# Smaller sample tiles: 16 samples with all 32 k in each, six gathers a tile, and a reordered start

**Profile.** The page is one execution under the profiler, slowest core; times in us unless marked ns, Lnnn a source line. Parts: engine busy times, 40 slices in busy tenths (PEclk is TensorE's granted clock), DMA queues, the critical chain, the costliest instruction groups (busy, mean ns, idle before and its releaser), DMA issues.

```text
span 892.2 us, 10214 instructions
## 1 busy us (share of the span) xinstructions
PE 850.7 (95%) x3054; PEld 569.1 (64%) x3054; DVE 817.2 (92%) x716; ACT 616.7 (69%) x769; POOL 777.2 (87%) x445
## 2 busy tenths in 40 slices
PE   0598999999999999999999999999999999999999
PEld 0365666666667666666666666666666666666664
DVE  2668999999999999999999999999999999999990
ACT  1356777767777777777677777768677776777752
POOL 6799999999998998999899899989989997877751
PEclk9799999999999999999999999999999999999999
DMA  4857777666666675765556667665675666556100
GB/s 156 217 131 194 197 192 208 183 182 187 168 155 157 167 190 153 184 186 158 153 153 184 177 164 189 162 159 157 167 189 159 179 179 161 147 153 178 51 3 0
DMA packets 93626, 143.32 MB, mean 161 GB/s; under 512 B 26225, under 2 KB 29553, under 8 KB 93122
## 3 DMA queue, kind: packets, MB, share of 16 engines
q1 hardware_dynamic: 86914, 138.59, 57.7%
q0 software_dynamic: 6144, 3.16, 2.2%
q10 hardware_dynamic: 512, 0.92, 0.4%
HBM read 135.28 MB, written 10.49 MB: 163 GB/s over the span
## 4 chain that ended last, share of the span: by engine, by line
POOL 38%; PE 35%; DVE 13%; issue 5%; ACT 4%; DMA 4%; SPq 1%; ACTq 0%; DVEq 0%
POOL prod_lo L427 28%; PE acc L483 13%; POOL rows L420 9%; PE acc L505 7%; PE acc L494 6%; PE acc L495 6%; DVE prod L638 6%; DVE pprod L629 3%; DVE prod_lo L643 3%; ACT prod_hi L701 2%; DMA right_sb<-x_mix 1%; DMA x_mix<-x_dram 1%; ACT right L693 1%; PE right L545 1%; DVE h_in L595 1%
## 5 line engine op out<-in xcount | busy, mean ns | idle before, releaser
L427 POOL TENSOR_TENSOR prod_lo<-prod,prod_hi 128x1024 fp32r<-128x1024 f32 x247 | 590.3, 2403 | 57.5 <-ACT prod_hi L701 54.7
L638 DVE TENSOR_TENSOR prod<-right,left 128x1024 f32<-128x1024 f32 x416 | 490.1, 1216 | 26.7 <-ACT right L693 17.5
L483 PE MATMUL acc<-prod,w_full 128*128 128x512 f32 x676 | 320.1, 596 | 1.2 <-ACT z L724 1.2
L494 PE MATMUL acc<-prod_hi,w_hi 128*128 128x512 f32 x750 | 305.0, 407 | 15.1 <-ACT prod_hi L701 13.2
L701 ACT CAST prod_hi<-prod 128x1024 fp32r<-128x1024 f32 x247 | 260.1, 1053 | 60.2 <-DVE prod L638 59.6
L505 PE MATMUL acc<-prod_lo,w_hi 128*128 128x512 f32 x750 | 298.2, 479 | 2.6 <-POOL prod_lo L427 2.5
L495 PE MATMUL acc<-prod_hi,w_lo 128*128 128x512 f32 x750 | 295.0, 393 | 0.0
L420 POOL DMA_INDIRECT rows<-in_tables,idx x192 | 186.2, 970 | 37.3 <-issue 32.8
L505 PEld LDWEIGHTS acc<-prod_lo,w_hi 128*128 128x128 f32 x750 | 139.7, 189 | 101.2 <-issue 72.3
L483 PEld LDWEIGHTS acc<-prod,w_full 128*128 128x128 f32 x676 | 128.3, 190 | 97.7 <-issue 82.3
L494 PEld LDWEIGHTS acc<-prod_hi,w_hi 128*128 128x128 f32 x750 | 141.4, 189 | 56.1 <-issue 16.3
(11 more groups left out here) (39 smaller groups left out, 89.6 us busy)
## 6 DMA issues: line engine op xcount, KB each, us to landing
left<-x_dram SPq DMA_DIRECT2D x190, 256.0 KB, 5.0
right_sb<-y_dram SPq DMA_DIRECT2D x128, 256.0 KB, 4.0
right_sb<-x_dram SPq DMA_DIRECT2D x95, 256.0 KB, 4.5
left<-x_dram SPq DMA_DIRECT2D x96, 80.0 KB
right_sb<-x_mix SPq DMA_DIRECT2D x96, 80.0 KB
y_dram<-y SPq DMA_DIRECT2D x31, 128.0 KB, 2.3
rows<-in_tables,idx POOLq DMA_INDIRECT x192, 3.8
x_dram<-x_sb SPq DMA_DIRECT2D x32, 96.0 KB, 1.8
```

Of the source, the lines that this page charges most:

```text
L427: nc.gpsimd.tensor_tensor(prod_lo[:, n % SPLIT_RING], prod[:, RING_NO[s, j] % RING], prod_hi[:, n % SPLIT_RING].bitcast(F32), ALU.subtract) \
L483: last = nc.tensor.matmul(acc, w_full[:, 2 * n + e, :], prod[:, RING_NO[s, j] % RING, e, :], start=(j in (0, NP0) and e == 0), stop=(final ...
L494: nc.tensor.matmul(acc, w_hi[:, 2 * w + e, :], hi, start=(j in (0, NP0) and e == 0), stop=False)
L638: nc.vector.tensor_tensor(prod[:, n % RING], r, two, ALU.mult).then_inc(multiplied, 1)
```

**Timings so far.**

| what | value |
|---|---|
| median of 3 runs | 893.01 us |
| the profiled run itself | 894.02 us |
| its span in the trace | 892.2 us |
| TensorE busy | 850.7 us (95%) |
| VectorE busy | 817.2 us (92%) |
| GpSimd busy | 777.2 us (87%) |
| ScalarE busy | 616.7 us (69%) |
| indirect DMAs issued by GpSimd | 192, 970 ns each |
| one TensorE record of a split product, at 40.87 us and at 47.14 us | 0.43 and 0.23 us |
| a plain (kind N) product | two records; a pair has four |
| write of x_sb to x_dram, issue to landing | 1.8 us |

**Computes.**

```python
# B=512 samples, F=48 features, K=32, C=128; layer 0 gives 64 maps onward and 64 out
e = stack([tbl_f[ids[:, f]] for f in range(48)], axis=1)          # 512 x 48 x 32
x0 = transpose(e, (0, 2, 1)); xk = x0
for i, (W, b) in enumerate(((W0, b0), (W1, b1))):
    cross = einsum('bkf,bkg->bkfg', x0, xk).reshape(B, K, F * fv)  # fv = 48, then 64
    z = relu(einsum('bkc,cd->bkd', cross, W) + b)
    if i != 1: xk, direct = split(z, 2, axis=2)
    else: direct = z
    results.append(direct)
h = concatenate([concatenate(results, axis=2).sum(axis=1), dense_ctx], axis=1)
h = relu(h @ W_top1 + b_top1); h = relu(h @ W_top2 + b_top2); y = h @ W_top3
```

**Change tried.** A tile is now 16 samples with all 32 k; eight groups of 16 partitions replace four of 32, and each tile has six gathers of its own. Four tiles (24 gathers) are fetched ahead, as 24 were before, and `rows` has six buffers of six. The halving of doubled weights is no longer done on the chip: the second of the two weights is laid as zero where a product stands alone, so two multiplications and one load fall away. The last layer 0 pair of tile 0 (0, 4) is of kind N. The copies and stores of tile 1 and the weights' high parts change places in the lists of ScalarE and TensorE, and right operands 3 and 2 of tile 0 are taken after the high parts of pairs 0 and 2. Of the products without use, 16 come between the transposes of tiles 0 and 1, and four ahead of each pair of tile 0 after the first (24 in one place before).

```diff
+
+HURRY = NP0 - 1
+assert KIND[RELIEF] == KIND[HURRY] == "P"
 
 
 def kind(s, j):
-    return "N" if j == RELIEF and s % 3 == 2 and s < RELIEF_UNTIL else KIND[j]
+    if j == RELIEF and s % 3 == 2 and s < RELIEF_UNTIL or j == HURRY and s == 0:
+        return "N"
+    return KIND[j]
 
...
 SPLIT = [j for j in range(NP) if KIND[j] != "N"]
-NATIVE = [j for j in range(NP) if KIND[j] == "N" or j == RELIEF]
+NATIVE = [j for j in range(NP) if KIND[j] == "N" or j in (RELIEF, HURRY)]
...
-PART = 32
-QUARTERS = P // PART
-GATHERS = F // QUARTERS
-PARTS = B // PART
-KT = COLS // PART
-
-HALF = KT // 2
+PART = COLS // K
+GROUPS = P // PART
+GATHERS = F // GROUPS
+
+HALF = K // 2
 XROWS = GATHERS * HALF
-GATHER_BUFS = 3
-GATHERED_FIRST = 2
+GATHER_BUFS = 6
+GATHERED_FIRST = 4
 
 LOW_LAG = 2
 DVE_LATE = 2
...
-WARM = 24
+WARM, WARM_MORE = 16, 4
...
         def save_x(queue, t):
-            queue.dma_start(x_dram[t % LEFTS].rearrange("(q j) (k c) -> (j k) q c", q=QUARTERS, k=HALF),
+            queue.dma_start(x_dram[t % LEFTS].rearrange("(q j) (k c) -> (j k) q c", q=GROUPS, k=HALF),
                             x_sb[:].rearrange("p q h s -> p q (h s)")).then_inc(x_saved, 16)
...
-            sp.dma_start(factors[:], factors_c).then_inc(factors_in, 16)
...
             sp.wait_ge(x_saved, 16)
             put_right_x(sp, 0, 0)
             put_left(sp, 0, 1)
-            sp.wait_ge(x_stored, 2)
-            save_x(sp, 1)
             put_left(sp, 0, 3)
             double_x(sp, 0)
...
                 if j == 0 and n >= GATHER_BUFS:
-                    pool.wait_ge(transposed, 2 * (n - GATHER_BUFS) + 2)
+                    pool.wait_ge(transposed, n - GATHER_BUFS + 1)
...
-                pe.wait_ge(gathered[t // 2], 16 * GATHERS)
+                pe.wait_ge(gathered[t], 16 * GATHERS)
...
-                flat = rows[:, t // 2 % GATHER_BUFS].rearrange("p j k -> p (j k)")
+                flat = rows[:, t % GATHER_BUFS].rearrange("p j k -> p (j k)")
                 for h in range(2):
                     last = nc.tensor.transpose(right[0:XROWS, ROWS_BANK, h * P:(h + 1) * P],
-                                               flat[:, t % 2 * 2 + h::K // HALF], ident[:])
+                                               flat[:, h::2], ident[:])
                 last.then_inc(transposed, 1)
 
...
+            def without_use(times):
+
+                for n in range(times):
+                    nc.tensor.matmul(acc1[:], w_hi[:, 0, :], w_hi[:, 0:COLS // C, :].rearrange("p n c -> p (n c)"),
+                                     start=True, stop=True)
+
             transpose(0)
+            pe.wait_ge(w_his, 1)
+            without_use(WARM)
             transpose(1)
-
-            pe.wait_ge(w_his, 1)
-            for n in range(WARM):
-                nc.tensor.matmul(acc1[:], w_hi[:, N0S, :], w_hi[:, N0S:N0S + COLS // C, :].rearrange("p n c -> p (n c)"),
-                                 start=True, stop=True)
-            pe.wait_ge(w_sum, 4)
-            pe.wait_ge(w_his, 2)
-            pe.wait_ge(w_los, 2)
-            pe.wait_ge(w1_in, 32)
+            pe.wait_ge(w_sum, 2)
+            pe.wait_ge(w_los, 1)
             for n in range((TILES + 1) * NP + LOW_LAG):
                 s, j = divmod(n, NP)
                 for t in (s + 1, s + 2):
                     if 2 <= t < TILES and rows_place(t) == (s, j):
                         transpose(t)
                 if present(s, j):
+                    if s == 0 and j:
+                        without_use(WARM_MORE)
+                    if (s, j) == (1, NP0):
+                        pe.wait_ge(w_his, 2)
+                        pe.wait_ge(w_los, 2)
+                        pe.wait_ge(w1_in, 32)
                     if kind(s, j) == "N":
                         contract_plain(s, j)
                     else:
...
             dve.wait_ge(gathered[0], 16 * GATHERS)
             dve.wait_ge(w0_in, 32)
-            dve.wait_ge(factors_in, 16)
             nc.vector.tensor_tensor(w0_s[:, 0], w0_s[:, 0], w0_s[:, 1], ALU.add).then_inc(w_sum, 1)
-            nc.vector.tensor_tensor(w0_n[:, 0], w0_n[:, 0], w0_n[:, 1], ALU.add).then_inc(w_sum, 1)
-            dve.wait_ge(w_sum, 2)
-            nc.vector.tensor_tensor(w0_s[:, 0], w0_s[:, 0], by_factor(N0N, N0S), ALU.mult).then_inc(w_sum, 1)
-            nc.vector.tensor_tensor(w_full[:, 0:N0N], w0_n[:, 0], by_factor(0, N0N), ALU.mult).then_inc(w_sum, 1)
+            nc.vector.tensor_tensor(w_full[:, 0:N0N], w0_n[:, 0], w0_n[:, 1], ALU.add).then_inc(w_sum, 1)
             dve.wait_ge(w_his, 1)
-            nc.vector.tensor_tensor(w_lo[:, N0S:], w1_s, w_hi[:, N0S:].bitcast(F32), ALU.subtract).then_inc(w_los, 1)
-            dve.wait_ge(w_his, 2)
             nc.vector.tensor_tensor(w_lo[:, 0:N0S], w0_s[:, 0], w_hi[:, 0:N0S].bitcast(F32), ALU.subtract) \
                 .then_inc(w_los, 1)
+            dve.wait_ge(w_his, 2)
+            nc.vector.tensor_tensor(w_lo[:, N0S:], w1_s, w_hi[:, N0S:].bitcast(F32), ALU.subtract).then_inc(w_los, 1)
 
             def sum_over_k(src, pair, dst):
-                return nc.vector.tensor_reduce(dst[:, pair * PART:(pair + 1) * PART],
-                                               src.rearrange("p t (b k) -> p b t k", b=PART), AX.XY, ALU.add)
+                return nc.vector.tensor_reduce(dst[:, 2 * pair * PART:2 * (pair + 1) * PART],
+                                               src.rearrange("p t (b k) -> p (t b) k", k=K), AX.X, ALU.add)
 
             def sum0(pair):
                 dve.wait_ge(y_direct, 2 * pair + 2)
 
         @block.scalar
         def _(act):
-            act.wait_ge(w1_in, 32)
-            nc.scalar.copy(w_hi[:, N0S:], w1_s).then_inc(w_his, 1)
-            act.wait_ge(bias_in, 16 * 2)
...
             take_x(0)
-            take_x(1)
+            act.wait_ge(w_sum, 1)
+            nc.scalar.copy(w_hi[:, 0:N0S], w0_s[:, 0]).then_inc(w_his, 1)
             act.wait_ge(x_saved, 16)
             put_left(act, 0, 0)
             put_right_x(act, 0, 1)
             put_left(act, 0, 2)
-            act.wait_ge(w_sum, 3)
-            nc.scalar.copy(w_hi[:, 0:N0S], w0_s[:, 0]).then_inc(w_his, 1)
-            for g in (0, 1, 3, 2):
-                take_right(0, g)
+            act.wait_ge(w1_in, 32)
+            nc.scalar.copy(w_hi[:, N0S:], w1_s).then_inc(w_his, 1)
+            act.wait_ge(bias_in, 16 * 2)
+            take_right(0, 0)
+            take_right(0, 1)
+            take_x(1)
+            act.wait_ge(x_stored, 2)
+            save_x(act, 1)
             for n in range((TILES + 1) * NP):
                 s, j = divmod(n, NP)
+                if (s, j) == (0, 3):
+                    take_right(0, 3)
+                    take_right(0, 2)
                 if present(s, j) and kind(s, j) != "N":
```

In `layer0_weights`, the host lays the zeros:

```diff
-                f, g = mix_features(p)[:2]
+                f, g, d = mix_features(p)
+                alone = d in (0, U // 2)
             else:
                 f, g = U * (slot - 1) + p % U, V * b + p // U
+                alone = slot - 1 == 2 * b and p // U < U
             laid[p, 0, n] = w[f, g]
-            laid[p, 1, n] = w[g, f]
+            if not alone:
+                laid[p, 1, n] = w[g, f]
```

More of the change, by code:

```diff
@@ L47 @@
 RELIEF, RELIEF_UNTIL = NP - 1, TILES - 4
-assert KIND[RELIEF] == "P"
+HURRY = NP0 - 1
+assert KIND[RELIEF] == KIND[HURRY] == "P"
 def kind(s, j):
-    return "N" if j == RELIEF and s % 3 == 2 and s < RELIEF_UNTIL else KIND[j]
+    if j == RELIEF and s % 3 == 2 and s < RELIEF_UNTIL or j == HURRY and s == 0:
+        return "N"
+    return KIND[j]
 SPLIT = [j for j in range(NP) if KIND[j] != "N"]
-NATIVE = [j for j in range(NP) if KIND[j] == "N" or j == RELIEF]
+NATIVE = [j for j in range(NP) if KIND[j] == "N" or j in (RELIEF, HURRY)]
 PLAIN_FIRST = NATIVE + SPLIT
@@ L112, in gathers_of_step @@
 def gathers_of_step(s):
-    todo = [(n, j) for n in range(GATHERED_FIRST, PARTS) for j in range(GATHERS)]
+    todo = [(n, j) for n in range(GATHERED_FIRST, TILES) for j in range(GATHERS)]
     done = [min(len(todo), 2 * x if x < 2 else 6 * x + 2) for x in (s, s + 1)]
@@ L155, in build @@
 def build(nc, ids, bases, dense, table, w0_plain, w0_split, w1_plain, w1_split, b0, b1, wt1, bt1, wt2, bt2, wt3,
-          factors_c, out):
+          out):
     with ExitStack() as ctx:
@@ L168, in build @@
         N1N, N1S = (2 * sum(1 for j in kinds if j >= NP0) for kinds in (NATIVE, SPLIT))
-        factors = sb("factors", [P, 2 * NP0], F32)
-        idx = sb("idx", [P, PARTS * GATHERS], I32)
-        idx_base = sb("idx_base", [P, PARTS * GATHERS], I32)
+        idx = sb("idx", [P, TILES * GATHERS], I32)
+        idx_base = sb("idx_base", [P, TILES * GATHERS], I32)
         rows = sb("rows", [P, GATHER_BUFS, GATHERS, K], F32)
         ident = sb("ident", [P, P], F32)
-        x_sb = sb("x_sb", [XROWS, QUARTERS, 2, PART], F32)
+        x_sb = sb("x_sb", [XROWS, GROUPS, 2, PART], F32)
         left = sb("left", [P, LEFTS * SLOTS, COLS], F32)
@@ L202, in build @@
```

(46 more changed lines are left out.)

**Predicted.** TensorE, busy 269.37 of 270 us from 130 us on, was taken to bound the kernel, so only the start could move: 893.0 less 3 to 6, likeliest 4.5, gave 888.5 us, between 885 and 892.

**Outcome.** Run time stayed within half a per cent, down by 0.31%.

| | before | after |
|---|---|---|
| median | 893.07 us (8 runs, 892.9 to 893.79) | 890.53 us (8 runs, 889.38 to 891.59) |
| ratio, 95% interval | | 0.9969 [0.996, 0.9979] |
| the profiled run itself, its span | 894.02, 892.2 us | 890.01, 888.2 us |
| TensorE, VectorE, GpSimd, ScalarE busy | 850.7, 817.2, 777.2, 616.7 us | 856.1, 815.9, 773.5, 619.4 us |

The account below looks back on a forecast made before the run.

Parts of the forecast that it names:

- the cap: Start of tile 0: GpSimd issues 24 gathers, the last at 35.84 us, before its first low part, possible only near 39.
- The early start: Tile 0's chain begins after six gathers, six slots of about 1.25 us earlier: 7.5 us.
- The idle time: TensorE, before tile 0's first low part, stands idle some 4 us and its clock falls, as before (0.59 mean).
- if the clock stays up: Tile 0's relu: 6 us gained in this case, against 3 us with the start near 47 instead of 50.12.
- that nothing is taken back: Tiles 1 and 2: operands come some 5 to 7 us earlier and don't take back the gain at tile 0's relu.
- TensorE's work per tile stays the same: From 130 us on: TensorE bounds the kernel with unchanged work per tile, so only the start moves, shifting the end equally.

**Why the forecast held in its range and missed in its size.**

888.5 us was forecast, between 885 and 892, and faster. Measured were 890.53 us against 893.07: 2.5 us gained where 4.5 had been the likeliest. The range held; of the steps behind it, some came true and some did not.

**The main cause of the outcome.** Tile 0 is contracted earlier: its copy of x comes 6.0 us earlier (15.49 instead of 21.47 us), as it waits for six gathers and not for twelve, and its first high part no longer waits for right operands 3 and 2. So TensorE starts at 27.7 instead of 40.1 us, and tile 0's relu came at 43.8 instead of 50.1. With tile 0 made to wait for twelve gathers again, the kernel took 894.44 us; with the two right operands taken first again, 892.92; with both, 898.11, 4.7 us above the kernel before beside it (893.38). So these two parts carry the gain (3.6 and 2.1 us alone, 7.3 together), and they also pay for what the rest of the change costs.

**What was right: the cap.** It was said that GpSimd's list of 24 gathers holds back its first low part, and with it the gain. In the trace 12.4 us of earlier start became 6.3 at the relu, and the first low part followed the last gather at 35.2 us. With 18 gathers ahead of it instead of 24 it came at 27.9 and the kernel took 887.70 us, 3.1 us less. Behind this limit lay another, TensorE's own list: the low part came 7.3 us earlier there and the relu only 2.7.

**The early start was over-sized by 1.5 us.** Six gathers less were taken as six slots, 7.5 us. The sixth gather was issued at 10.7 us and its rows were there at 14.7, four microseconds later, where the twelfth had taken 2.4. While it ran the DMA share was 0.51 (the last weights landed at 13.4 us), and 0.08 while the twelfth ran before. That these loads delayed it was not tested.

**The idle time was over-sized, and the clock held up, in part by luck.** Some 4 us of idle time at a falling clock were expected ahead of the first low part, and the relu 3 us earlier, or 6 if the clock stays up. The idle time was 2.07 us in the trace, one reason being that the gathers ended 1.6 us earlier than before, with fewer slow issues among them. The granted clock, which had been 0.50 (1.2 GHz) from 26 to 32 us, was 1.00 (2.4 GHz) from 33 to 35 and from 36 to 42 us, and the relu gained 6.3 us. Not every run has this luck. A kernel with the very same start, changed only in how z is written later on, had its gathers end 0.9 us later: it was idle for 2.97 us, its clock fell to a mean of 0.78 from 36 to 42 us, and its relu gained 3.8 us. The products without use work against the idle time, and at their full price: without the sixteen inside tile 0 the idle time was 4.9 us, the clock 0.50 from 36 to 42 us, and the kernel took 890.84 us, the same. "The default state is throttled, and activity releases the throttle", says the Trainium skill (TensorE: Matmul & The Clock Gate, section "What's actually happening"). The trace agrees: a product's record took 0.43 us behind an idle stretch, at a clock of 0.50, and 0.23 us after a busy one, at 1.00.

**The step that failed: that nothing is taken back.** It was said that TensorE's work per tile stays the same and that the later tiles keep what the relu gains. Of 6.3 us at the relu of tile 0, 5.1 were left at tile 1 and 4.0 at the end.

The first 1.2 us went into the store of y of tile 0, which took 4.45 us instead of 2.98, less what the load behind it gave back (3.21 instead of 3.43). The store's time goes with what else the DMAs do while it runs, in all eight traces: 2.3 us at a DMA share of 0.25 to 0.39, 2.9 to 3.0 at 0.42 to 0.53, 4.45 at 0.66 and 5.2 at 0.72 to 0.78. From the relu of tile 0 to that of tile 1 it took 15.5, 15.6 to 15.7, 16.8 and 17.4 to 17.6 us, in the same order. No run changed this alone. Where the relu of tile 0 came later, at 46.30 us from the same start, the store took 2.28 us and the lead at tile 1 was still 3.9 us: so a lead won by luck at tile 0 is partly lost here.

The other 1.3 us melted away at 47 ns a tile, where nothing had been expected. Two places hold it. One follows from a longer instruction: ScalarE's write of z took 1.23 us instead of 1.18, as its elements now stand 128 bytes apart instead of 64, and right behind it comes the high part that TensorE waits for at pair 4. A step takes 40 ns more there and 29 less at a wait for GpSimd further on; if the two are set against each other, some 11 ns of the 47 are left. That this write reaches TensorE is shown: with z written straight it took 0.69 us, the distance between TensorE's products at pair 4, which had grown from 226 to 272 ns, was 227 again, and the period of a tile fell by 25 ns; the kernel took 889.64 us. The other place is larger: 34 ns a tile, in products of pairs 13 to 15 behind the transposes of later rows. It stayed with z written straight (38 ns), and its cause is open. The busy shares could not tell any of this: TensorE was busy for 269.4 and 269.5 of 270 us in both.

The Trainium skill says of SBUF that "each access that crosses to a new line pays a penalty", the lines being 16 bytes long (SBUF — State Buffer, section "Door 1: The DMA port swizzle"). The runs agree on the large step, 0.69 us straight against 1.18 to 1.23 with a stride. By that rule alone the strides of 64 and 128 bytes would cost the same, and the measurement, 51 ns apart, decides.

**What stays open.** The two profiled runs are 4.0 us apart and the medians 2.5, since the one before was slower and the one after faster than its median, and single runs of the changed kernel lie between 889.4 and 891.6 us. The start can scatter by as much: two traces with the same start were 2.5 us apart at the relu of tile 0 and 1.3 us at tile 3. In the kernel with 18 gathers ahead, three runs with a mean clock of 0.998 took 887.17 to 887.75 us and the one with 0.994 took 888.54; in the changed kernel the mean clock (0.994 and 0.996) does not sort the runs. Not taken back one by one were the zeros laid into the weights, the plain last pair, and the new places of tile 1's copy and store. They are in the 4.7 us with the products inside tile 0 and the 47 ns a tile, and their single shares are not known.

**What to carry to other kernels.**

When a start is shortened, list everything that the first result has to meet: here one data chain, GpSimd's list of gathers and TensorE's own list lay within a few microseconds of each other, and shortening one only moved the wait to the next. Products without use that keep the clock up are themselves work on the path: they have to be priced against the clock they save. A start read from one trace can be off by luck, so look for another kernel with the same start before a microsecond is explained. And a change of tile shape changes strides in small instructions; in a kernel whose bounding engine is 99% busy, compare the start of the same event in both traces tile by tile, as busy shares don't show 50 ns a tile.

**What the runs showed of the hardware.**

- ScalarE's 128 x 512 activation from PSUM into SBUF: 692 ns written straight, 1176 with a stride of 64 bytes, 1227 with 128 bytes.
- VectorE's sum over 32 of 128 x 1024 floats: 1210 ns read straight, 1932 ns read with a stride of 64 bytes between the summed elements.
- TensorE's clock was low again after the 2 us in which it waited for the relu of tile 0 in the kernels before and after (a record of 0.43 us and not 0.23), but in the profiled runs with twelve gathers before tile 0, with right operands first, with both, with 18 gathers ahead and without products inside tile 0 it was not: after the same wait the products were at full speed. The same gap in the work can cost the clock or not.
- A 128 KB store of y took from 2.3 us at a DMA share of 0.25 to 0.39 to 5.2 us at 0.72 to 0.78.
- GpSimd's issue of an indirect DMA takes 0.94 us as a rule; among the 24 at the start, one to three in each trace took between 1.2 and 3.1 us, and not the same ones.
- The store of x in pieces of 128 instead of 256 bytes took 1.9 instead of 1.8 us from issue to landing (medians).
